# Middle pipeline of a two-layer transformer block: queries and keys turned by transposes, the split's remainder on VectorE, its third part on GpSimd

**Profiler page.** How to read it: one execution, slowest core, us unless ns; L and a number is a source line. 1 busy time by engine, 2 the same in 40 slices (tenths; PEclk the granted TensorE clock), 3 DMA queues, 4 the chain that set the end, 5 groups by cost and what they waited for, 6 DMA issues and landing times. The chain is left out here.

```text
span 3325.5 us, 73205 instructions
## 1 busy us (share of the span) xinstructions
PE 3024.1 (91%) x28756; PEld 1362.8 (41%) x28756; DVE 2537.2 (76%) x4696; ACT 2316.0 (70%) x4177; POOL 336.5 (10%) x1109
## 2 busy tenths in 40 slices
PE   9669999999999999997997499999999999999888
PEld 6412333333333333333775144444444444545443
DVE  7688999999999999991775485958686777768345
ACT  3237888888888888886453277677777777776755
POOL 0220000000000000001664100010000000100000
PEclk9879999999999999999999599999999999999999
DMA  5520101010101010000134898988898989888311
GB/s 192 169 82 11 43 11 43 11 43 11 43 11 43 11 43 11 11 2 1 58 108 148 263 305 280 304 284 279 277 301 283 304 272 303 285 291 297 103 67 39
DMA packets 340375, 469.23 MB, mean 141 GB/s; under 512 B 28256, under 2 KB 314944, under 8 KB 337472
## 3 DMA queue, kind: packets, MB, share of 16 engines
q1 hardware_dynamic: 337408, 462.70, 43.0%
q10 hardware_dynamic: 576, 1.57, 0.2%
q0 software_dynamic: 2048, 0.27, 0.1%
HBM read 249.18 MB, written 214.70 MB: 139 GB/s over the span
## 5 line engine op out<-in xcount | busy, mean ns | idle before, releaser
L573 DVE TENSOR_REDUCE b_MX<-b_pS 128x2 f32<-128x1024 f32 x1024 | 1204.9, 1221 | 132.4 <-PE b_pS L462 121.5
L556 ACT ACTIVATE b_PT<-b_pST 128x512 f32<-128x512 f32 x2048 | 1064.6, 601 | 221.6 <-PE b_pST L491 221.5
L491 PE MATMUL b_pST<-b_QS,b_KS 98*32 98x512 bf16 (+1 forms) x8192 | 629.3, 383 | 8.0 <-ACT b_PT L556 7.1
L1027 DVE TENSOR_REDUCE f_MX<-f_pS 128x1 f32<-128x512 f32 (+3 forms) x896 | 468.1, 583 | 87.2 <-PE f_pS L877 44.3
L504 PE MATMUL b_pO<-b_PT,b_V 128*32 128x512 f32 x4096 | 531.7, 595 | 0.2 <-ACT b_PT L556 0.2
L990 ACT ACTIVATE f_PT<-f_pST 128x768 f32<-128x768 f32 (+3 forms) x480 | 339.2, 717 | 250.6 <-PE f_pST L935 247.5
L491 PEld LDWEIGHTS b_pST<-b_QS,b_KS 98*32 98x32 bf16 (+1 forms) x8192 | 218.0, 95 | 535.3 <-ACT b_PT L556 390.1
L462 PE MATMUL b_pS<-b_KS,b_QS 64*128 64x512 bf16 x2048 | 367.1, 394 | 62.5 <-DVE b_MX L573 30.7
L993 ACT ACTIVATE f_PT<-f_pST 128x1024 f32<-128x1024 f32 (+2 forms) x448 | 370.7, 865 | 60.5 <-PE f_pST L877 60.2
L1033 DVE CUSTOM_DVE_ANT_0 f_BD<-f_pS,f_BD 128x384 f32<-128x384 f32 (+2 forms) x512 | 254.7, 529 | 151.9 <-PE f_pS L875 69.3
L875 PE MATMUL f_pS<-f_KS,f_QS 96*128 96x512 bf16 (+3 forms) x1004 | 288.1, 338 | 47.6 <-DVE f_MX L1033 25.1
(11 more groups left out here) (189 smaller groups left out, 2919.0 us busy)
## 6 DMA issues: line engine op xcount, KB each, us to landing
f_BD<-RS SPq DMA_DIRECT2D x128, 768.0 KB, 5.5
PS<-f_BD SPq DMA_DIRECT2D x112, 768.0 KB, 7.1
RS<-f_RB SPq DMA_DIRECT2D x128, 512.0 KB, 6.7
f_REL<-PS SPq DMA_DIRECT2D x128, 512.0 KB, 8.7
QKS<-a_PARTS SPq DMA_DIRECT2D x32, 384.0 KB, 4.4
b_QS<-QKS SPq DMA_DIRECT2D x384, 32.0 KB, 2.1
QKS<-m_PARTS SPq DMA_DIRECT2D x32, 384.0 KB, 4.4
f_QS<-QKS SPq DMA_DIRECT2D x192, 64.0 KB, 5.5
```

Of the source, the lines that this page charges most:

```text
L491: ins = nc.tensor.matmul(bank[k:k + DP, :], KS[u // UNITS % 2][rows, h, j * P + k:j * P + k + DP], QS[u % 4][rows, h, :], start=True, stop ...
L556: nc.scalar.activation(PT[s % PTS][:, h, :], pST[n % ST_BANKS][:, :], ACT.Exp).then_inc(st_taken, 1)
L573: nc.vector.tensor_reduce(part, pS[n % S_TILES][:, :, :], AX_X, ALU.max).then_inc(item_taken, 1)
L1027: nc.vector.tensor_reduce(MX[g % 2][:, h, 3 - cc:4 - cc], bank[:, 0:width], AX_X, ALU.max).then_inc(item_taken, 1)
```

**Starting point.**

| what | value |
|---|---|
| time, median of 3 (lowest, highest) | 3327.45 us (3318.23, 3332.39) |
| profiled execution's own time | 3327.33 us |
| its span | 3325.5 us, 73205 instructions |
| busy over the span | PE 3024.1 us (91%), DVE 2537.2 (76%), ACT 2316.0 (70%), POOL 336.5 (10%) |
| stretch 1650 to 1700 us, inside the middle stage: busy | PE 50.00 us, DVE 39.04, ACT 26.23, POOL 32.43; granted clock 1.00 |
| stretch 1700 to 1750 us: busy | PE 50.00 us, DVE 38.56, ACT 26.22, POOL 33.09; granted clock 1.00 |

**Reference program.**

```python
x = _layernorm(x + _L0_attn_ref(...))      # attention over 2 x 2048 tokens, 16 heads of 16
x = _layernorm(x + _L0_ffn_ref(...))       # tree of sigmoid gates, 256 leaves
x = _layernorm(x + _L1_attn_ref(...))
x = _layernorm(x + _L1_ffn_ref(...))
# in _L1_attn_ref:
qkv = x @ w_attn                           # C = 256 to 3C
q, k, v = jnp.split(qkv, 3, axis=2)
rk, rv = embk[rel], embv[rel]              # rel = tril(i - j)
att = einsum('bhtd,bhsd->bhts', q, k) * scale + einsum('bhtd,tsd->bhts', q, rk)
```

**Patch.** The four 128x128 blocks of `QKR` are turned by the transpose instruction in place of a matmul with the identity that starts and accumulates. TensorE's subtraction of the high part, with the negated identity `MINUS`, goes. VectorE subtracts the high part instead, from PSUM into a new f32 buffer `REST` in SBUF, one period later and as the first thing in its period. ScalarE's bf16 copy that makes the middle part reads `REST` and moves within its period from the front to just before the copy that makes the high part. The subtraction that makes the low part moves from VectorE to GpSimd, behind the Newton steps of the period, and reads `REST`. The next turn into the same PSUM bank waits for VectorE's subtraction in place of the low part.

```diff
--- before.py
+++ after.py
@@ -1066,7 +1066,7 @@
 def middle_stage(nc, sem, pre, ident, X, AO, wt, fetched, QKS, VS, kept):
 
     tr_ready, tr_copied = sem(pre + "tr_ready"), sem(pre + "tr_copied")
-    weights_made, weights_taken, minus_made = sem(pre + "weights_made"), sem(pre + "weights_taken"), sem(pre + "minus_made")
+    weights_made, weights_taken, rest_ready = sem(pre + "weights_made"), sem(pre + "weights_taken"), sem(pre + "rest_ready")
     logits_ready, gates_ready, leaves_ready = sem(pre + "logits_ready"), sem(pre + "gates_ready"), sem(pre + "leaves_ready")
     branches, vst_set = sem(pre + "branches"), sem(pre + "vst_set")
     ready = dict(c=sem(pre + "proj_ready"), d=sem(pre + "out_ready"))
@@ -1074,7 +1074,7 @@
     variance, guessed = sem(pre + "variance"), sem(pre + "guessed")
     rooted, shifted = ({s: sem(pre + s + name) for s in "cd"} for name in ("_rooted", "_shifted"))
     qk_ready, qkv_ready, rot_ready, v_taken = sem(pre + "qk_ready"), sem(pre + "qkv_ready"), sem(pre + "rot_ready"), sem(pre + "v_taken")
-    turned, hi_ready, hi_off = sem(pre + "turned"), sem(pre + "hi_ready"), sem(pre + "hi_off")
+    turned, hi_ready = sem(pre + "turned"), sem(pre + "hi_ready")
     mid_ready, lo_ready, x_kept = sem(pre + "mid_ready"), sem(pre + "lo_ready"), sem(pre + "x_kept")
     v_stored = [sem(pre + f"v_stored{i}") for i in range(2)]
     qk_stored = [sem(pre + f"qk_stored{i}") for i in range(2)]
@@ -1089,7 +1089,7 @@
         sb = lambda name, shape, dt=F32: c.enter_context(nc.sbuf_tensor(pre + name, shape, dt))
         ps = lambda name, shape: c.enter_context(nc.psum_tensor(pre + name, shape, F32))
         WG, WL = sb("WG", [P, 2, LEAVES]), sb("WL", [P, 2, C])
-        MINUS = sb("MINUS", [P, P], BF16)
+        REST = [sb(f"REST{i}", [P, 4, P]) for i in range(2)]
         xT = {k: [sb(f"{k}T{i}", [P, 2, P]) for i in range(2)] for k in "axly"}
         G = [sb(f"G{i}", [P, 2, LEAVES]) for i in range(2)]
         PL = [sb(f"PL{i}", [P, 2, LEAVES // 2]) for i in range(2)]
@@ -1137,11 +1137,14 @@
             for i in range(2):
                 nc.gpsimd.memset(VST[i][:, :, :, :], 0.0).then_inc(vst_set, 1)
             per_root = 1 + 2 * ROOT_STEPS
-            for p in range(PROJ, OUT + T):
+            for p in range(PROJ, PERIODS):
                 r = p - PROJ
                 sums = [(s, p - lag, "cd".index(s)) for s, lag in (("d", OUT), ("c", PROJ)) if 0 <= p - lag < T]
                 column = lambda t, i: t[r % 2][:, i:i + 1]
-                pool.wait_ge(guessed, r + 1)
+                if p > HALVES:
+                    pool.wait_ge(lo_ready, p - HALVES)
+                if sums:
+                    pool.wait_ge(guessed, r + 1)
                 for s, n, i in sums:
                     nc.gpsimd.tensor_scalar(column(VAR, i), column(VAR, i), -0.5, None, ALU.mult).then_inc(rooted[s], 1)
                 for k in range(ROOT_STEPS):
@@ -1154,6 +1157,12 @@
                 for s, n, i in sums:
                     pool.wait_ge(rooted[s], (n + 1) * per_root)
                     nc.gpsimd.tensor_scalar(column(SHIFT, i), MV[r % 2][:, i, 0:1], -1.0, column(DEV, i), ALU.mult, ALU.mult).then_inc(shifted[s], 1)
+                if 0 <= p - HALVES < T:
+                    n = p - HALVES
+                    for s, k, i in sums:
+                        pool.wait_ge(shifted[s], k + 1)
+                    pool.wait_ge(mid_ready, n + 1)
+                    nc.gpsimd.tensor_tensor(part(n, 2), REST[n % 2][:, :, :], part(n, 1), ALU.subtract).then_inc(lo_ready, 1)
 
         @block.tensor
         def _(pe):
@@ -1215,17 +1224,10 @@
             def turn(n):
                 pe.wait_ge(rot_ready, 2 * (n + 1))
                 if n >= 2:
-                    pe.wait_ge(lo_ready, n - 1)
+                    pe.wait_ge(rest_ready, n - 1)
                 for ch in range(4):
-                    ins = nc.tensor.matmul(pT[n % 2][:, ch * P:(ch + 1) * P], QKR[n % 2][:, ch * P:(ch + 1) * P], ident[:, :],
-                                           start=(ch == 0), stop=(ch == 3), skip_group_check=True)
+                    ins = nc.tensor.transpose(pT[n % 2][:, ch * P:(ch + 1) * P], QKR[n % 2][:, ch * P:(ch + 1) * P], ident[:, :])
                 ins.then_inc(turned, 1)
-
-            def take_hi_off(n):
-                if n == 0:
-                    pe.wait_ge(minus_made, 1)
-                pe.wait_ge(hi_ready, n + 1)
-                nc.tensor.matmul(turned_of(n), MINUS[:, :], part(n, 0), start=False, stop=True, skip_group_check=True).then_inc(hi_off, 1)
 
             pe.wait_ge(fetched, 16 * len(wt))
             for p in range(PERIODS):
@@ -1256,8 +1258,6 @@
                     turn(p - QKV)
                 if live(LOGITS):
                     logits(p - LOGITS)
-                if live(QKV):
-                    take_hi_off(p - QKV)
 
         @block.scalar
         def _(act):
@@ -1285,14 +1285,11 @@
                 nc.scalar.activation(part(n, 0), turned_of(n), ACT.Copy).then_inc(hi_ready, 1)
 
             def second_part(n):
-                act.wait_ge(hi_off, n + 1)
-                nc.scalar.activation(part(n, 1), turned_of(n), ACT.Copy).then_inc(mid_ready, 1)
-
-            nc.scalar.activation(MINUS[:, :], ident[:, :], ACT.Copy, scale=-1.0).then_inc(minus_made, 1)
+                act.wait_ge(rest_ready, n + 1)
+                nc.scalar.activation(part(n, 1), REST[n % 2][:, :, :], ACT.Copy).then_inc(mid_ready, 1)
+
             for p in range(PERIODS):
                 live = lambda lag: 0 <= p - lag < T
-                if live(HALVES):
-                    second_part(p - HALVES)
                 if live(0):
                     copy("a", p, ready["c"])
                 if p == 0:
@@ -1308,6 +1305,8 @@
                     copy("x", p - LOGITS, logits_ready)
                 if live(X2_T):
                     copy("y", p - X2_T, qkv_ready)
+                if live(HALVES):
+                    second_part(p - HALVES)
                 if live(QKV):
                     first_part(p - QKV)
                 if live(LOGITS):
@@ -1341,9 +1340,11 @@
                 nc.vector.scalar_tensor_tensor(out=heads(QKR[n % 2][:, C:2 * C]), in0=heads(pQK[:, C:2 * C]), scalar=float(D) ** -0.5,
                                                in1=wt["EK"][:, :].unsqueeze(1).broadcast_to([P, H, D]), op0=ALU.mult, op1=ALU.add).then_inc(rot_ready, 1)
 
-            def third_part(n):
-                dve.wait_ge(mid_ready, n + 1)
-                nc.vector.tensor_tensor(part(n, 2), turned_of(n), part(n, 1), ALU.subtract).then_inc(lo_ready, 1)
+            def take_hi_off(n):
+                dve.wait_ge(hi_ready, n + 1)
+                if n >= 2:
+                    dve.wait_ge(lo_ready, n - 1)
+                nc.vector.tensor_tensor(REST[n % 2][:, :, :], turned_of(n), part(n, 0), ALU.subtract).then_inc(rest_ready, 1)
 
             def add(s, n):
                 dve.wait_ge(ready[s], n + 1)
@@ -1394,6 +1395,8 @@
 
             for p in range(PERIODS):
                 live = lambda lag: 0 <= p - lag < T
+                if live(HALVES):
+                    take_hi_off(p - HALVES)
                 sums = [(s, p - lag) for s, lag in (("d", OUT), ("c", PROJ)) if live(lag)]
                 for step in (add, spread):
                     for s, n in sums:
@@ -1405,8 +1408,6 @@
                 if live(QKV):
                     split_qk(p - QKV)
                     split_v(p - QKV)
-                if live(HALVES):
-                    third_part(p - HALVES)
                 if live(TREE):
                     tree((p - TREE) // 2, (0, SPLIT) if p % 2 == 0 else (SPLIT, DEPTH))
```

**Outcome.** Faster: a run takes 0.8% less time than it did.

| | before | after |
|---|---|---|
| median (lowest to highest) | 3327.45 us (3318.23 to 3332.39) | 3298.49 us (3297.01 to 3303.79) |
| ratio, 95% interval | | 0.992 (0.9903 to 0.9936) |
| profiled execution's own time, span | 3327.33, 3325.5 us | 3303.79, 3301.9 us |

The medians differ by 29.0 us; the ratio stands for 26.6 us, between 21 and 32. The profiled execution of after was the longest of its five; the two spans differ by 23.6 us.

The account below looks back on a forecast made before the run. TensorE was taken to set the middle pipeline's period, with GpSimd level after the change. Full periods 14 us plus draining periods 3.5, less under 1 for the last subtraction: 17 us off 3327.45, 3310.5 us, 8 times in 10 within 3300 to 3322.

Parts of the forecast that it names:

- The mechanism: Middle pipeline, steady periods: TensorE sets the 7.15 us pace; 0.67 us leaves it, giving about 6.5 us.
- The full periods: Middle pipeline: taken at 6.55 us each; 23 full periods at 0.6 us save 14 us.
- the loss: Full periods: GpSimd needs 6.3 to 6.5 us, level with TensorE; jitter keeps part of the gain, so 6.55 us.
- GpSimd's wait: Full period before the change: GpSimd idles 2.16 us, so its chain takes 4.99 us of the 7.15.
- GpSimd's subtraction: Added 128x512 subtraction on GpSimd in the middle pipeline: estimated at 1.25 to 1.45 us.
- The longer last subtraction: Last subtraction of the middle pipeline: its greater length costs under 1 us.
- The drain: Nine draining periods with a turn, middle pipeline: about 0.4 us saved in each, 3.5 us.
- The strongest way to the other side: Middle pipeline: VectorE's traffic stretches GpSimd's subtraction over 2.5 us; period 7.5 us, kernel about 3338 us; slower by over 0.5%: 0.06.

**Why the prediction was right or wrong.**

**The mechanism held.** The prediction said that TensorE's queue sets the middle stage's period, and that four transposes in place of eight matmul instructions (0.44 us for 0.89) and one subtraction less (0.22 us) shorten it. That is the main cause of the gain: from the first turn to GpSimd's memset of `f_KS` behind the stage, the stretch below, the kernel takes 200.9 us in place of 221.5, 20.6 us less, and a repeat of each kernel gave 200.7 and 221.5. With the turn alone put back to matmuls the full period was 6.94 us; with the transposes alone it was 6.78; with both 6.57, from 7.16. With the low part moved from GpSimd back to VectorE it was 6.63, so the shorter queue of TensorE, and not GpSimd having taken that work, made most of the gain.

**The full periods: right, for a partly wrong reason.** 0.67 us of TensorE's work left the period and 0.08 was given up, from 7.16 to 6.57; the forecast was 6.55. The forecast laid the loss on GpSimd, whose load it put level with TensorE's. It had read GpSimd's wait from one period of before, 2.16 us; in about every other period it was 2.76, as in this row of before:

```profile
1712.93 0.38 POOL L1146 TENSOR_SCALAR m_VAR<-m_VAR 128x1 f32<-128x1 f32 x2 [2.75 <-DVE m_DEV L1371]
```

GpSimd's subtraction took 1.16 us, not 1.25 to 1.45, and GpSimd still waited 0.39 us or more in each full period. The loss came from ScalarE's copy of the normalised tile: the logits matmuls read it, and the shorter turn ahead of them no longer covers it, so they held the queue 0.95 us and not 0.86. The transposes alone showed the same 0.94. The 22 full intervals gave 13.0 us, where 23 periods at 0.6 had been put at 14. The longer last subtraction, put at under 1 us, cost 0.1.

**The drain: the mis-sized term.** It was put at 0.4 us for each of nine periods, 3.5 us, without a working, less even than the 0.67 us that leaves TensorE's queue; it measured 7.7 us (51.7 to 44.0). The forecast left out what the subtraction waited for. When the logits matmuls have run out, TensorE waited for ScalarE's high part, 0.89 us between the end of the turn and the subtraction, and that went with it: two late draining periods fell from 5.89 and 5.66 us to 4.43 and 4.33. The six periods without logits gave 5.9 of the 7.7 us. The wait was shown by itself. With the subtraction kept but issued later, behind the leaves' matmuls, and the same instructions on every engine, the full periods stayed at 7.15 us and three of those draining periods fell by 0.75 to 0.87 us, until the leaves' matmuls ran out as well.

**GpSimd and VectorE did meet.** The strongest way to the other side was that VectorE's traffic stretches GpSimd's subtraction to over 2.5 us. It did not: the subtraction took 1.15 to 1.21 us throughout. The stretching went the other way. In one draining period a 128x64 product on VectorE took 1.11 us in place of 0.23, and the interval between turns was 6.42 us, where before had 5.88, with 1.93 us in which TensorE waited for the turn's operand. The product can account for at most 0.88 us of that: with the low part back on VectorE, and so no large instruction on GpSimd, the same interval still took 6.13 us and TensorE waited 1.65. What else fills VectorE's queue there was not tested. In full periods the subtraction falls beside VectorE's residual sums out of PSUM and its statistics, which kept their 0.41 us; a 128x2 sum for the layernorm took 0.47 us in place of 0.17 in three of them, and the period stayed at 6.57.

**The total: outside the stretch, open.** The forecast of 3310.5 us stood for 17 us. The stretch gave 20.6. The measured ratio, 0.992 (0.9903 to 0.9936), stands for 26.6 us, and of a second run, 0.9911 (0.9894 to 0.9927), for about 30 (24 to 35). The median of 3298.49 us lies 1.5 us under the range of 3300 to 3322; the ratio, taken on 3327.45, gives 3300.8, at its lower end. So some microseconds lie outside the stretch that was explained, where the kernels have nearly the same instructions. The profiles don't place them: the filling of the pipeline ahead of the first turn took 52.6 and 49.2 us before, 47.5 and 49.2 after, in step with the granted clock there (0.84, 0.90, 0.94, 0.90), and what follows the stretch took 1504.3 and 1507.5 us before, 1505.9 and 1497.4 after. Yet the runs show a pattern. Each of the four measurements of a kernel made from after gained more by its ratio than its stretch explains: 6 and 9 us for after itself, 8 with the turn by matmuls (18 against 10.2), 9 with the low part on VectorE (27 against 18.2). The two kernels made from before did not (10.6 against 12.1 with the transposes alone, 6.3 against 3.0 with the subtraction later). That speaks for a real effect of the change outside the stretch; what it is was not found.

**What to carry to other kernels.**

Read the price of an instruction on the limiting engine from its start to the start of the next one, and its wait as well; then ask in which periods other work fills that wait, since a filled wait is free, as here in the full periods, and costs its whole length where that work has run out, as here in the drain. When a queue gets shorter, look at what stands next in it: an operand that came just in time before can be late now, as the logits' was by 0.09 us. A subtraction that a matmul does in PSUM costs little time but puts another engine's result into TensorE's order; moving it off is worth more than its 0.22 us (with the turn left as matmuls the stretch gave 10.2 us over 32 tiles, 0.32 us a tile).

**What the runs showed of the hardware.**

A turn of four 128x128 f32 blocks held TensorE 0.44 us by transposes and 0.89 us by matmuls with the identity, with one and two instructions for each block, at a granted clock of 1.00.

While a large GpSimd subtraction on SBUF ran, a small VectorE product of two SBUF operands did not finish until it had ended. From the timelines of after, and then of after again, GpSimd and VectorE in the draining period:

```profile
1758.88 1.16 POOL L1165 TENSOR_TENSOR m_PARTS<-m_REST,m_PARTS 128x512 bf16<-128x512 f32 x1
1759.01 1.11 DVE L1391 TENSOR_TENSOR m_PL<-m_PL,m_G 128x64 f32<-128x64 f32 x1
1760.16 0.23 DVE L1393 TENSOR_TENSOR m_PL<-m_PL 128x64 f32<-128x64 f32 x1
```

```profile
1759.94 1.21 POOL L1165 TENSOR_TENSOR m_PARTS<-m_REST,m_PARTS 128x512 bf16<-128x512 f32 x1
1760.15 1.07 DVE L1391 TENSOR_TENSOR m_PL<-m_PL,m_G 128x64 f32<-128x64 f32 x1
```

In both, the VectorE product ends 0.07 to 0.08 us behind GpSimd's instruction (1760.12 against 1760.04, 1761.22 against 1761.15), while the same shape has a median of 0.23 to 0.24 us over the stage. With the turn put back to matmuls a 128x32 product of two SBUF operands took 1.08 us beside GpSimd's subtraction, where the shape took 0.21. Against that, in full periods the subtraction left VectorE's large instructions alone:

```profile
1697.04 1.16 POOL L1165 TENSOR_TENSOR m_PARTS<-m_REST,m_PARTS 128x512 bf16<-128x512 f32 x1
1697.15 0.41 DVE L1353 TENSOR_TENSOR X<-m_pA,X 128x256 f32<-128x256 f32 x1
1697.48 0.41 DVE L1357 BATCH_NORM_STATS2 m_dBN<-X 128x6 f32<-128x256 f32 x1
```

It did not leave all alone. In three full periods of after and five of its repeat, a 128x2 sum with one operand in SBUF began 0.69 to 0.71 us into the subtraction, took 0.47 to 0.49 us in place of 0.17, and ended 0.02 to 0.03 us behind it:

```profile
1625.51 1.16 POOL L1165 TENSOR_TENSOR m_PARTS<-m_REST,m_PARTS 128x512 bf16<-128x512 f32 x1
1626.21 0.47 DVE L1370 TENSOR_SCALAR m_VAR<-m_MV 128x2 f32<-128x2 f32 x1 [0.20 <-ACT X L1279]
```

In the drain the same line with 128x1 elements kept its 0.15 us inside the subtraction.

The Trainium skill (SBUF — State Buffer, two separate sides) says that VectorE and GpSimd share one pair of ports, which a GpSimd instruction that reads SBUF and a VectorE instruction with two SBUF inputs, or in a mode that uses both of VectorE's ports, take in turn, each for its whole length. The product rows agree with it, and so do the rows of the residual sum, which has one input in PSUM, and of the statistics, which have one input. The 128x2 sum has one input as well; whether it ran in such a mode no row here shows.
